# Where VectorE's and ScalarE's loops over the images begin

**Trace summary.** The page is one execution under the profiler, slowest core; times in us unless marked ns, Lnnn a source line. Parts: engine busy times, 40 slices in busy tenths (PEclk is TensorE's granted clock), DMA queues, the critical chain, the costliest instruction groups (busy, mean ns, idle before and its releaser), DMA issues.

```text
span 3507.0 us, 66609 instructions
## 1 busy us (share of the span) xinstructions
PE 2944.9 (84%) x23376; PEld 2083.2 (59%) x23376; DVE 2528.4 (72%) x5877; ACT 1938.9 (55%) x3323; POOL 1165.3 (33%) x986
## 2 busy tenths in 40 slices
PE   1544898969989898989789898898989899898989
PEld 1423565746656566666556666565756666565667
DVE  5558687776868777686777768686777768677761
ACT  5142755628365563837456383745647384655644
POOL 0010433505243251524325152433515242342514
PEclk9667999989999999999999899999999999999999
DMA  8100000000000000000000000000000000000000
GB/s 211 32 19 1 1 20 2 1 20 1 20 2 20 2 1 20 1 21 1 20 2 1 20 1 20 1 20 2 1 21 1 21 1 20 2 19 2 1 10 10
DMA packets 26231, 52.40 MB, mean 15 GB/s; under 512 B 11506, under 2 KB 15250, under 8 KB 25811
## 3 DMA queue, kind: packets, MB, share of 16 engines
q1 hardware_dynamic: 15056, 40.16, 4.2%
q10 hardware_dynamic: 10754, 7.00, 0.9%
HBM read 33.78 MB, written 13.37 MB: 13 GB/s over the span
## 4 chain that ended last, share of the span: by engine, by line
issue 45%; PE 24%; DVE 12%; POOL 10%; DVEq 6%; ACT 2%; ACTq 1%; DMA 1%; POOLq 0%; SPq 0%
DVEq L1095 5%; POOL h_lo L1045 5%; DVE scr L1485 5%; PE PS L632 3%; PE PS L631 3%; PE PS L630 3%; PE PS L485 2%; PE PS L487 2%; PE PS L486 2%; PE PS L488 2%; PE PS L489 2%; DVE t L1589 2%; POOL rstd L1040 2%; POOL t L1053 1%; POOL V L1057 1%
## 5 line engine op out<-in xcount | busy, mean ns | idle before, releaser
L1045 POOL TENSOR_TENSOR h_lo<-h,h_hi 128x512 f16<-128x512 f32 x768 | 940.8, 1258 | 794.9 <-ACT h_hi L937 794.9
L630 PE MATMUL PS<-W2hl,h_hi 128*128 128x192 f16 x3072 | 755.7, 246 | 0.0
L631 PE MATMUL PS<-W2hl,h_hi 128*128 128x192 f16 x3072 | 755.7, 246 | 0.0
L632 PE MATMUL PS<-W2hl,h_lo 128*128 128x192 f16 x3072 | 755.7, 246 | 0.0
L944 ACT ACTIVATE h<-PS,b_col 128x512 f32<-128x512 f32 x768 | 532.7, 696 | 346.5 <-PE PS L489 344.0
L1485 DVE TENSOR_SCALAR_CACHE_REDUCE scr<-gw,PS 128x1024 f16<-128x1024 f32 x384 | 490.4, 1277 | 16.7 <-ACT gw L913 6.3
L1589 DVE SCALAR_TENSOR_TENSOR t<-PS,mg,t 128x192 f32<-128x192 f32 x512 | 208.4, 414 | 386.3 <-PE PS L632 333.9
L937 ACT CAST h_hi<-h 128x512 f16<-128x512 f32 x768 | 463.4, 623 | 0.0
L1040 POOL TENSOR_TENSOR rstd<-rstd,half_exp 128x4 f32<-128x4 f32 x64 | 66.4, 1038 | 929.5 <-DVE rstd L1299 929.5
L485 PE MATMUL PS<-X,W1hi 128*128 128x512 f16 x768 | 292.0, 380 | 50.4 <-ACT h L944 28.0
L982 ACT CAST WT<-PS 128x512 f16<-128x512 f32 x256 | 137.7, 589 | 343.4 <-PE PS L673 343.0
(11 more groups left out here) (360 smaller groups left out, 6085.4 us busy)
## 6 DMA issues: line engine op xcount, KB each, us to landing
x_main<-x SPq DMA_DIRECT2D x16, 512.0 KB, 5.0
out<-o_main SPq DMA_DIRECT2D x16, 512.0 KB, 2.9
gw<-x SPq DMA_DIRECT2D x8, 768.0 KB, 7.3
rem<-x SPq DMA_DIRECT2D x16, 256.0 KB, 4.8
out<-rem SPq DMA_DIRECT2D x16, 256.0 KB, 3.5
E<-x SPq DMA_DIRECT2D x4, 768.0 KB, 8.3
X<-x SPq DMA_DIRECT2D x4, 768.0 KB, 8.8
h_lo<-L_ffn_w ACTq DMA_DIRECT2D x2, 576.0 KB, 7.1
```

Of the source, the lines that this page charges most:

```text
L630: mm(o, h_hi[:, u % 2, j, tok], W2hl[:, e * HT + j, 0:CH], start=False, stop=False)
L631: mm(o, h_hi[:, u % 2, j, tok], W2hl[:, e * HT + j, CH:2 * CH], start=False, stop=False)
L632: last = mm(o, h_lo[:, u % 2, j, tok], W2hl[:, e * HT + j, 0:CH], start=False, stop=j == HT - 1)
L1045: g.tensor_tensor(h_lo[:, u % 2, j, :], h32[:, k % 4, :], h_hi[:, u % 2, j, :], ALU.subtract).then_inc(s.h_lo_done, 1)
```

**Timings so far.**

| what | value |
|---|---|
| median of 3 runs | 3513.54 us |
| profiled execution, its own time / its span | 3508.87 / 3507.0 us |
| mean granted TensorE clock | 0.932 |
| busy: TensorE / VectorE / ScalarE / GpSimd | 84% / 72% / 55% / 33% |
| VectorE's idle time before line 1296, put down to "issue" | 45.0 us in all, longest 3.6 us |
| TensorE's waits for VectorE's normalised tokens (line 1308) | 142.6 us in 49 waits, longest 6.5 us |
| ScalarE's idle time before its first cast of the turn at 1789.97 us, "issue" | 2.45 us |
| TensorE's idle time ahead of the attention's first transposes at 1943.99 us | 2.67 us |

**Task.**

```python
# per image: 1024 tokens x 192 channels
x = x + conv_mixer(group_norm(x))                 # clustering mixer on pooled 8x8 maps, upsampled
t = tokens(x)
u = layer_norm(t)
q, k, v, g = split(u @ W_qkvg + b_qkvg, 4)
scores = softmax(q @ k.T * 192 ** -0.5)
gw = softmax(g @ W_gp); gw = gw @ gw.T            # 1024 x 1024 gate
mask = the int(1024 * 0.2) = 204 largest of each row of gw
a = scores * mask; a = a / (a.sum(-1) + 1e-8)
t = t + (a @ v) @ W_proj + b_proj
u = layer_norm(t)
p = softmax(u @ gate_w + gate_b), the top 2 of 4 experts, renormalised
t = t + sum_e p_e * (gelu(u @ w1_e + b1_e) @ w2_e + b2_e)     # 192 -> 768 -> 192
```

**Modification.** VectorE's loop body now runs from expert unit 0 through the attention and the next image's `tokens_and_gates` to the first four counts of the next search. ScalarE's runs from step 18 of the up-projection (`TURN = 3 * HT`, the start of unit 3) through the attention and `tokens_and_gates` to step 17 of the next turn. What stood before and behind the body is unrolled outside accordingly, so each engine's sequence of instructions on data is the same; only the place of the jump differs. TensorE's and GpSimd's loops are untouched.

```diff
--- before.py
+++ after.py
@@ -56,6 +56,9 @@
 SEARCH_Z, SEARCH_DENS = 0.738, 0.24
 SHARED = ROUNDS - 1
 ACT_TILES = TILES // 2
+
+
+TURN = 3 * HT
 
 
 C_ID, C_UP, C_GRP, C_HM, C_P4, C_LT, C_UT, C_IOTA = 0, 128, 640, 736, 740, 744, 760, 776
@@ -948,8 +951,8 @@
                 if j == HT - 1:
                     high_hidden(f, k)
 
-            def experts(f, early, search_image):
-                for k in range(early, STEPS):
+            def experts(f, early, search_image, to=STEPS):
+                for k in range(early, to):
                     expert_step(f, k)
                     if search_image is not None and k % HT == HT - 1 and 1 <= k // HT <= SHARED:
                         count_round(search_image, k // HT - 1)
@@ -1002,14 +1005,15 @@
                 count_round(0, r)
             attention(0, None, True)
 
-            def turn(i, following):
-                tokens_and_gates(i, i - 1)
-                experts(i - 1, EARLY, i)
-                attention(i, i - 1, following)
-
+            tokens_and_gates(1, 0)
+            experts(0, EARLY, 1, TURN)
             with act.Fori(1, LAST) as i:
-                turn(i, True)
-            turn(LAST, False)
+                experts(i - 1, TURN, i)
+                attention(i, i - 1, True)
+                tokens_and_gates(i + 1, i)
+                experts(i, EARLY, i + 1, TURN)
+            experts(LAST - 1, TURN, LAST)
+            attention(LAST, LAST - 1, False)
             high_parts(X2, s.x2t_done, s.x2t_hi, LAST, 0)
             router_exp(LAST)
             experts(LAST, 0, None)
@@ -1575,8 +1579,6 @@
             def experts(f, search_image):
 
                 slots = search_slots(search_image) if search_image is not None else [([[]] * 4, [])] * UNITS
-                if search_image is not None:
-                    first_counts()
                 for u in range(UNITS):
                     if u >= 2:
                         dve.wait_ge(s.y_acc, 4 * (UNITS * f + u - 1))
@@ -1655,14 +1657,15 @@
                     step()
             attention(0, None, True)
 
-            def turn(i, following):
-                tokens_and_gates(i, i - 1)
+            tokens_and_gates(1, 0)
+            first_counts()
+            with dve.Fori(1, LAST) as i:
                 experts(i - 1, i)
-                attention(i, i - 1, following)
-
-            with dve.Fori(1, LAST) as i:
-                turn(i, True)
-            turn(LAST, False)
+                attention(i, i - 1, True)
+                tokens_and_gates(i + 1, i)
+                first_counts()
+            experts(LAST - 1, LAST)
+            attention(LAST, LAST - 1, False)
             second_variance(1)
             second_norm(LAST, 1)
             low_second(LAST, range(4))
```

**Estimate beforehand.** TensorE was taken to set the pace wherever it is fed. From 3513.5 us, 43 us went at the norms, 43 us came back at unit 0 and about 11 us came for the clock: 3524 us, range 3494 to 3546 us.

**Outcome.** The edit hardly moved the run time (+0.25%).

The changed kernel takes 3520.0 us (median of 13 runs, 3517.32 to 3525.3), the kernel before 3513.04 us on the same chips (13 runs, 3504.71 to 3514.76). The ratio is 1.0025, with a 95% interval of 1.0017 to 1.0034: slower by a quarter of a per cent. The profiled execution of before is one of its quicker ones, so their distance, 11.8 us, is larger than that of the medians, 7.0 us.

What follows compares the result with a forecast made beforehand.

Steps and rivals of the forecast that it cites:

- The gain at the norms: At the norms, moving VectorE's jump away starts the chain TensorE waits for about 3.3 us earlier: 13 x 3.3 = 43 us off.
- The price at unit 0: Ahead of expert unit 0, VectorE's moved jump stalls the waiting TensorE 3.3 us a turn: 13 x 3.3 = 43 us back.
- The clock at unit 0: After resting some 3.7 us at unit 0, TensorE could run at granted clock 0.50: up to 1.6 us a turn, at most 21 us.
- The sum: Whole kernel: 3513.5 - 43 + 43 + about 11 (half of the clock's bound) = about 3524 us.
- what the clock would win back at the norms: At the norms the clock had long fallen and VectorE sets the pace, so little is won back; no figure given.
- ScalarE's jump: Off the path before (2.45 us) and, with four up-projection banks ahead of it, still so at step 18; nothing in the sum.
- The way to the other side: Jumps disturb each other; apart, 1.3 us less at unit 0, clock left up: 17 us less, 3497 us; chance of faster 0.28.

**Why the prediction was right, and where a step of it missed.**

**The outcome, and its cause.** The forecast was 3524 us, in a range from 3494 to 3546 us, with slower as the likeliest side; measured were 3520.0 us against 3513.04 us. The cause of the outcome is that VectorE's jump back to the top of its loop costs it a standstill in either place (3.43 us at the norms before, 3.10 us ahead of expert unit 0 after, means of 13), and that the change moved it from one place where TensorE waits for VectorE to another. At the norms a turn became 3.46 us shorter; ahead of expert unit 0, where TensorE has both down-projection banks full, it became 2.92 us longer; the clock, below, took more than the difference. With the same jump put one unit later, where VectorE waits 6.12 us for TensorE in any case, the kernel took 3475.18 us, 1% less than the kernel before. The place alone is worth 45 us against the changed kernel: 38 us are the standstill (2.93 us a turn), and the clock behind the norms gives 15 us more, of which the experts take 8 us back.

**The gain at the norms was sized rightly.** It was put at 3.3 us a turn, from an idle time of 3.41 us which a chain of norms and a wait of TensorE followed directly; it measured 3.46 us.

**The price at unit 0 was right in kind and a little too high.** It was put at the same 3.3 us, since VectorE's first update released TensorE there after 0.44 us of waiting already. It measured 2.92 us: the standstill is 3.06 to 3.22 us there, instead of 3.18 to 3.61 us at the norms, and it takes in the 0.17 us for which VectorE was idle there before.

**The clock at unit 0 is the step that failed.** The prediction held that TensorE, after a rest of 3.7 us there, could run at half the clock for 3 us, since it had done so behind 2.67 us of idle time ahead of the attention. It priced this at up to 1.6 us a turn, 21 us in all, and took half of it, 11 us, into the sum. The rest measured 3.33 us, and at twelve of the thirteen jumps the granted clock stayed at 1.00 through it and the 10 us behind it; only behind the first it fell to 0.50, for 3.4 us. The length of one idle time was a poor guide, and the comparison was not firm: in the kernel before, the idle time ahead of the attention (2.6 to 2.9 us) is followed by such a fall in six turns and not in five, the two turns with a longer search left out. The price itself was well read: the turns with a fall take 1.6 us more from unit 0 to the last attended tile than those without.

**The sum came near by luck.** A price of like size, which the prediction did not have, took the place of the clock at unit 0: 0.96 us a turn in the projections and gates behind the router, some 12 us in all. With the norms shortened, TensorE ran 5.7 us of this work at 1.2 GHz (granted clock 0.52 over 6 us) instead of mostly some 3.5 us. In single turns the time goes with the clock in both kernels: the two turns of the kernel before that had 5.3 us at the lower level there took 34.8 us for this part, and the one turn of the changed kernel that had 3.5 us took 33.9 us, against 35.0 to 35.1 us in its other twelve. The prediction had only asked what the clock would win back at the norms ("little"), and not what it would take behind them. In the eleven turns of usual length the changed kernel spends 17.1 us each at the lower clock, no more than the kernel before (17.1 or 20.5 us), but more of it falls on work for which the others wait. Why the clock rose later there was not tried. A last 0.37 us a turn, from unit 0 to the last attended tile, fits with the fall ahead of the attention, which the changed kernel has in all of these eleven turns.

**ScalarE's jump is off the path in both places, as said.** The prediction left it out of the sum, at the norms and at step 18. With only ScalarE's loop turned the kernel took 3508.19 us, a ratio to the kernel before of 0.9995 (0.9986 to 1.0004); with only VectorE's turned it took 3520.91 us, as with both.

**The way to the other side had a true core.** The prediction's strongest case for a faster kernel was that jumps which nearly coincide lengthen each other, and that VectorE's alone might cost 1.3 us less. With ScalarE's moved away, VectorE's standstill at the norms fell from 3.43 us to 3.08 us (mean of 13), and the norms from 15.75 us to 15.42 us. That is 0.35 us, not 1.3 us. With VectorE's moved away instead, ScalarE's standstill there fell from 2.70 us to 2.26 us (mean of the 12 that are put down to "issue").

**What to carry to other kernels.**

In a profile, look for an idle time that comes once in each turn of a hardware loop, at its end, and is put down to "issue", with a packet of an instruction queue in it: here it was some 3 us of VectorE, and it went with the jump when the jump was moved. The place of the jump in the body is free to choose. Look through the engine's waits for one that is longer than the standstill and in which no other engine waits for this one, and let the body begin there. Moving the jump off one critical wait says nothing until the new place has been read in the same way: which engine is idle there, and what it waits for. And look at the granted clock behind the place that is shortened: here it took back 0.96 us of the 3.46 us. An engine with buffers to spare gives more choice: ScalarE, four banks deep, came about a microsecond late at step 18 and had its old rhythm two units on.

**What the runs showed of the hardware.**

- A jump put into a wait of 6.12 us left that wait at 6.12 us in each turn (6.11 to 6.12 us): the standstill does run beside the wait and is not added to it.
- Two engines' jumps at nearly the same time lengthen one another: VectorE's standstill was 0.35 us shorter with ScalarE's jump moved away, and ScalarE's 0.44 us shorter with VectorE's moved away. By what is not shown.
- 3.3 us of idle time of TensorE at expert unit 0 left its granted clock at 1.00 at twelve of thirteen jumps. At the norms it fell to 0.50 in each of the changed kernel's thirteen turns: in the turn that begins at 1993.7 us, after 2.22 us of idle time of TensorE and 0.6 us into the 1.5 us of work behind it, before the next idle time of 2.55 us.
